# Graph hops: the right sides' lo parts read from SBUF in place of a PSUM copy

### What does this kernel compute?

```python
h = jnp.maximum(_layernorm(x, axis=-1), 0.0)          # x: (8, 2048, 128)
# adj: (2048, 2048), the same one for both branches; weight: (128, 128, 7)
def step(carry, _):
    nxt = jnp.einsum('ij,bjc->bic', adj, carry)
    return (nxt, nxt)
_, xs = lax.scan(step, h, None, length=3)             # adj h, adj^2 h, adj^3 h
parts = [h[..., None], hops, hops]                    # 1 + 3 + 3 terms
y = jnp.einsum('bnik,iok->bno', jnp.concatenate(parts, axis=3), weight)
out = x + y
```

### Which lines change?

`right_by_psum` holds only for the first hop. In the second and third hop `right_hi` makes no copy into PSUM, `right_lo` reads the right side where it lies in SBUF (`r_sum`, or the block itself), and GpSimd writes a slot of `r_sum` again once the lo part of its old content is made, where before it waited for the hi part, which ScalarE makes after the copy.

```diff
         def right_by_psum(k):
-            return k >= QB
+
+            return QB <= k < QB * NP
...
                         elif older < QB:
                             pool.wait_ge(turned, UNITS)
                             pool.wait_ge(r_ready, QB)
+                        elif right_by_psum(older):
+                            pool.wait_ge(r_hi_ready, older + 1)
                         else:
-                            pool.wait_ge(r_hi_ready, older + 1)
+                            pool.wait_ge(r_ready, older + 1)
```

### What did one profiled run look like?

One profiled execution on the slowest core, in us unless ns is written; L12 is line 12 of the kernel. 1 busy time (PEld: TensorE's weight loads), 2 busy tenths in 40 slices (PEclk: granted clock), 3 DMA queues, 4 the chain that ended last, 5 costly groups with the idle time before them and its releaser, 6 DMA issues.

```text
span 963.5 us, 13451 instructions
## 1 busy us (share of the span) xinstructions
PE 957.2 (99%) x4272; PEld 790.3 (82%) x4272; DVE 780.2 (81%) x1315; ACT 631.7 (66%) x1071; POOL 616.0 (64%) x418
## 2 busy tenths in 40 slices
PE   8999999999999999999999999999999999999998
PEld 7888888888888888888888888888888888888887
DVE  7889698868868887887679779888997678789875
ACT  6899887876777776655565655656555565655552
POOL 3344599989999989733466286676855472293340
PEclk9999999999999999999999999999999999999999
DMA  7999977847644775942343226556542224224433
GB/s 204 285 262 286 276 282 283 319 161 261 250 171 145 288 262 223 368 152 92 105 153 132 88 90 221 213 184 247 182 154 95 102 88 153 88 101 170 150 126 132
DMA packets 58023, 181.70 MB, mean 189 GB/s; under 512 B 5984, under 2 KB 6240, under 8 KB 55392
## 3 DMA queue, kind: packets, MB, share of 16 engines
q1 hardware_dynamic: 48736, 155.67, 47.5%
q10 hardware_dynamic: 9216, 25.17, 6.7%
HBM read 136.77 MB, written 44.04 MB: 188 GB/s over the span
## 4 chain that ended last, share of the span: by engine, by line
PE 91%; POOL 4%; issue 2%; DVE 1%; DMA 1%; ACT 0%; SPq 0%; POOLq 0%; DVEq 0%; ACTq 0%
PE ps_proj L888 27%; PE ps_proj L889 27%; PE ps_proj L890 27%; PE ps_proj L812 3%; PE ps_proj L810 3%; PE ps_proj L811 3%; POOL a_raw L730 2%; PE ps_turn L793 1%; POOL u_blocks L730 1%; POOL r_sum L756 1%; DVE u_blocks L1163 1%; PE ps_proj L832 1%; DMA a_raw<-panels 0%; DVE a_lo L1126 0%; DMA u_blocks<-weight 0%
## 5 line engine op out<-in xcount | busy, mean ns | idle before, releaser
L888 PE MATMUL ps_proj<-r_ring,a_hi 128*128 128x512 f32 x1248 | 485.9, 389 | 0.5 <-DVE a_lo L1126 0.3
L889 PE MATMUL ps_proj<-r_ring,a_hi 128*128 128x512 f32 x1248 | 485.5, 389 | 0.0
L890 PE MATMUL ps_proj<-r_ring,a_lo 128*128 128x512 f32 x1248 | 485.5, 389 | 0.0
L1163 DVE TENSOR_TENSOR u_blocks<-u_blocks,ps_proj 128x512 f32<-128x512 f32 x468 | 307.2, 684 | 112.2 <-PE ps_proj L890 111.6
L966 ACT ACTIVATE a_hi<-a_raw 128x1024 fp32r<-128x1024 f32 x138 | 146.6, 1062 | 263.2 <-PE ps_proj L890 260.4
L756 POOL TENSOR_TENSOR r_sum<-u_blocks 128x512 f32<-128x512 f32 x172 | 237.1, 1399 | 108.8 <-ACT r_ring L1003 108.2
L888 PEld LDWEIGHTS ps_proj<-r_ring,a_hi 128*128 128x128 f32 x1248 | 234.2, 188 | 50.8 <-DVE r_ring L1141 1.1
L890 PEld LDWEIGHTS ps_proj<-r_ring,a_lo 128*128 128x128 f32 x1248 | 234.2, 188 | 48.6
L889 PEld LDWEIGHTS ps_proj<-r_ring,a_hi 128*128 128x128 f32 x1248 | 234.2, 188 | 48.5
L1141 DVE TENSOR_TENSOR r_ring<-ps_turn,r_ring 128x512 fp32r<-128x512 f32 x308 | 197.7, 682 | 5.5 <-ACT r_ring L1003 5.5
L1126 DVE TENSOR_TENSOR a_lo<-a_raw,a_hi 128x1024 fp32r<-128x1024 f32 x105 | 141.5, 1347 | 21.9 <-ACT a_hi L966 21.9
(11 more groups left out here) (56 smaller groups left out, 593.3 us busy)
## 6 DMA issues: line engine op xcount, KB each, us to landing
a_raw<-panels SPq DMA_DIRECT2D x96, 512.0 KB, 3.6
a_raw<-a_sums SPq DMA_DIRECT2D x64, 512.0 KB, 3.2
y_spill<-a_raw SPq DMA_DIRECT2D x32, 512.0 KB, 4.4
u_blocks<-panels SPq DMA_DIRECT2D x32, 512.0 KB, 5.3
u_blocks<-y_spill SPq DMA_DIRECT2D x16, 1024.0 KB, 6.1
a_sums<-a_raw ACTq DMA_DIRECT2D x21, 512.0 KB, 4.2
a_raw<-x_units SPq DMA_DIRECT2D x32, 256.0 KB, 3.8
out<-u_blocks ACTq DMA_DIRECT2D x32, 256.0 KB, 2.3
```

The lines of the kernel that those rows point to most:

```text
L888: nc.tensor.matmul(bank, hi, u_lo, start=j == 0 and not more, stop=False, skip_group_check=more)
L889: nc.tensor.matmul(bank, hi, u_hi, start=False, stop=False, skip_group_check=more)
L890: last = nc.tensor.matmul(bank, lo, u_hi, start=False, stop=j == QB - 1, skip_group_check=more)
L1163: last = nc.vector.tensor_tensor(to, to, ps_hop[e % QB], ALU.add if into[b] > 0 else ALU.subtract)
```

### How long did it take before?

| | |
|---|---|
| median of 3 runs | 966.51 us (964.97 to 967.05) |
| profiled execution | 965.28 us, span 963.5 us |
| TensorE matmul (PE) busy | 957.2 us, 99% |
| VectorE (DVE) busy | 780.2 us, 81% |
| ScalarE (ACT) busy | 631.7 us, 66% |
| GpSimd (POOL) busy | 616.0 us, 64% |
| granted TensorE clock | full in every slice |

### What happened to the run time?

The edit cost 1.5% of the run time.

The changed kernel takes 979.84 us (median of 6 runs, 977.72 to 984.54) against 965.39 us (6 runs, 964.65 to 967.05): a ratio of 1.0153, 95% interval 1.0137 to 1.0169, or 14.5 us slower. The profiled execution took 977.72 us, the shortest of the six.

A forecast was written before the change was run, and what follows sets the result against it. The prediction took TensorE to bound the kernel: the copies' end returns nothing, and VectorE falling short in 35 steps by 0.15 us adds about 5 us to 966.3 us, giving 972 us, range 966 to 983.

The forecast's parts named there:

- TensorE bounds the two hops: Second and third hop: TensorE works almost without a gap, its only waits there being 0.2 us for a right lo part.
- ScalarE's copies are off the path: About 214 ScalarE copies, some 124 us, go; ScalarE idles 237.3 us waiting for TensorE, so their end returns nothing.
- the lo parts and sums would take turns: VectorE's right lo parts, reading only SBUF, and GpSimd's sums take turns; a lo part meeting a sum waits up to 1.29 us.
- The price of about 1 us a step: A meeting of VectorE's lo parts with GpSimd's sums costs about 1 us in each step where it happens.
- a right lo part alone would be near 0.55 us from SBUF: On VectorE, an undisturbed right lo part reading SBUF takes near 0.55 us, a little under the 0.64 us before.
- the way to no loss: Sums released by a lo part's end hardly meet lo parts; time stays at 966.3 us; chance of within 0.2%: 0.24.
- it would move sums onto left lo parts: GpSimd starts its next sum only after VectorE has read the old one, so sums move onto the next left lo part.
- the term for what reaches TensorE: Where two- and three-target products follow each other, slack falls short by 0.15 us; 35 steps give about 5 us at TensorE.
- an average slack of 0.85 us: VectorE's 88.6 us of waiting for TensorE, taken as about 0.85 us in each of 104 steps of some 5.7 us.

### Why the direction was right and the size was wrong

The main cause: VectorE and GpSimd hold each other up when an instruction of VectorE takes both inputs from SBUF while GpSimd works there. After the change the right lo parts (VectorE's subtraction of the rounded right side from the raw one) do that as well as the left ones. With the whole change in place but GpSimd's adds of the second and third hop cut to 16 of 512 columns, the kernel took 965.13 us, the time of before, where the change as it stands took 979.84 us. With no copies and the right lo parts reading SBUF, and GpSimd released as early as before, it took 983.87 us; with the later release alone 965.52 us; with the copies alone taken away 965.04 us.

The Trainium skill, "SBUF — State Buffer", section "Who interferes with whom", states that a VectorE instruction with two SBUF inputs contends with a GpSimd instruction that reads SBUF, that one with at most one SBUF input does not (outside some modes), and that the one issued second is blocked. The traces agree: right lo parts went from 0.682 us (one input in PSUM) to 0.93 us beside GpSimd's whole adds and to 0.684 us beside short ones, while the gathers, with one input in PSUM, stayed at 0.68 us. A left lo part that began 0.01 us after an add of 1.29 us took 2.36 us, where one alone took 1.223 us.

Point by point:

- That TensorE bounds the two hops and that ScalarE's copies are off the path was right. Without the copies alone ScalarE's wait for TensorE grew from 237.3 to 345.3 us and the time stayed.
- That the lo parts and sums would take turns, read off a left lo part of 2.36 us beside a sum, was right. The price of about 1 us a step held where products have two targets, where a pair of right lo parts took 2.38 us in place of 1.28 us; in the product with three targets it was 1.6 us, with pairs of 2.9 us. The instruction beside the 2.36 us was no sum, though, but an addition of x (the residual), as GpSimd's line in the kernel before shows:

```profile
586.54 1.29 POOL L764 TENSOR_TENSOR u_blocks<-u_blocks,a_raw 128x512 f32<-128x512 f32 x1 [2.33 <-DMA a_raw<-x_units]
```

- That a right lo part alone would be near 0.55 us from SBUF was wrong. It came from taking a meeting for the plain sum of two lengths (2.36 less 1.29 us, 1.07 us, for a left lo part alone). Alone, the left lo part took 1.223 us and the right one 0.684 us, as from PSUM.
- That the later release would bring sums and lo parts into step, named as the way to no loss, did not happen: the right lo parts still took 0.93 us. At most the later release softens the loss, by about 4 us (983.87 less 979.84), and the kernel of 983.87 us differs also in what its lo parts subtract. That it would move sums onto left lo parts was right: with the later release alone these went from 1.349 to 1.422 us, at no cost in time.
- The step that failed is the term for what reaches TensorE: 35 steps at 0.15 us, about 5 us, where 14.5 us were measured (12.5 us in the profiled execution). It took an average slack of 0.85 us for every step (and a step for 5.7 us, where it is 5.44 us), and set the same small shortfall against all steps with two or three targets. In the trace the shortfall is large in a few places and nil elsewhere. In the first products of the third hop VectorE had been idle for 6.93 of 55.00 us in the kernel before, some 0.7 us in each of ten steps, and a meeting took 1.10 us; after the change it was busy 54.59 of 55.00 us and ran 0.40 us a step behind TensorE, for a loss of 4.1 us. Around the product with three targets, where GpSimd has two sums a row and no pause, 4.0 and 2.9 us were lost in a few steps: VectorE took 8.26 us from one pair of right lo parts to the next. ScalarE's waits for late sums (7.0 us there, in the second hop) were not on the path, as no right lo part waited for a hi part.
- The term also counted GpSimd's sums alone. The 32 additions of x, which it left out, meet the lo parts too: with these cut short the kernel took 973.23 us, so they carry 6.6 us of the loss, that in the first products of the third hop with it. The sums alone cost some 8 us (973.23 less 965.02 for the kernel before, timed beside it).

### What carries over to other kernels?

A copy into PSUM by an idle engine can be worth keeping just because it takes one input of a VectorE instruction out of SBUF: before you remove it, add up what GpSimd does in the same steps. Judge the slack of an engine in the fullest steps, not by its mean, and count every instruction of the other engine that can meet it, not only the ones that the change is about. A test that cuts the other engine's instructions to a few columns, with all waits kept, tells such a meeting from a dearer read in one run.

### What did the runs show that was not expected?

- From SBUF or from PSUM, an undisturbed fp32 lo part of 512 columns took the same: 0.684 and 0.682 us.
- The contended kernel that held GpSimd back longer was the faster one, 979.84 against 983.87 us, with 186.3 against 232.1 us of right lo parts. The slower one also subtracts the hi part from itself, so the release is not shown to be the whole reason.
- The contended kernel also varies more from run to run: 977.72 to 984.54 us, where the kernel before stayed within 964.65 to 967.05 us.
